# Feed-forward's depthwise convolution: nine taps shared out anew among four engines

## The diff under test

The sum of the nine taps now grows in PSUM: VectorE adds three taps in place to the bank that TensorE has left, and then a partial sum that Pool made. ScalarE multiplies two taps into `prod`, Pool multiplies one and adds both products to it in `part`. The GELU reads the bank. There are four banks for these sums instead of two, and TensorE takes one up again when its GELU is done; `hid` has three buffers, so tile i + 1 is expanded when VectorE is done with tile i - 2. `acc` is gone.

```diff
@@ -61,7 +61,10 @@
 HID = 4 * C
 NH = HID // P
 PE_TAPS = (0, 4, 8)
-DVE_TAPS = tuple(t for t in range(TAPS) if t not in PE_TAPS)
+ACT_TAPS, POOL_TAP = (1, 2), 3
+DVE_TAPS = (5, 6, 7)
+BANK_W = (2, 3, 6, 7)
+NHID = 3
 
 DI, DS, DTR = 2 * C, 16, 4
 GN = 16
@@ -1311,17 +1314,36 @@
         PS, ident, stream = T["PS"], T["ident"], T["stream"]
         xc, sq, xn = sb("xcf", [P, N]), sb("sqf", [P, N]), sb("xnf", [P, N])
         ln = LayerNorm(nc, T, sem, sb, "ln2_", stream, xn, T["ln2w"], T["ln2b"], xc, sq)
-        hid = sb("hid", [P, 2, A1, A1])
+        hid = sb("hid", [P, NHID, A1, A1])
         diag = sb("diag", [P, NH, len(PE_TAPS), P])
-        acc = sb("acc", [P, 2, N])
+        prod = sb("prod", [P, 2, len(ACT_TAPS), CH])
+        part = sb("part", [P, 2, CH])
         act_h = sb("act_h", [P, NH, N])
-        S = {n: sem("ff_" + n) for n in ("zero", "diag", "h_mm", "h_cp", "taps_mm", "dw", "gelu", "out", "added")}
+        S = {n: sem("ff_" + n) for n in ("zero", "diag", "h_mm", "h_cp", "taps_mm", "prod", "part", "dw", "gelu", "out",
+                                         "added")}
         TILES = [(b, k) for b in range(B) for k in range(NH)]
 
         with nc.Block() as block:
             @block.gpsimd
             def _(pool):
                 pool.memset(hid[:], 0.0).then_inc(S["zero"], 1)
+                for n in range(len(TILES) * NCH):
+                    i, c = divmod(n, NCH)
+                    k = TILES[i][1]
+                    p = part[:, n % 2, :]
+                    if c == 0:
+                        pool.wait_ge(S["h_cp"], (i + 1) * NCH)
+                    if n >= 2:
+                        pool.wait_ge(S["dw"], n - 1)
+                    pool.tensor_scalar(p.rearrange("p (h w) -> p h w", w=W),
+                                       rows(hid[:, i % NHID], c, POOL_TAP // 3, POOL_TAP % 3),
+                                       T["wdw"][:, k, POOL_TAP:POOL_TAP + 1], None, ALU.mult).then_inc(S["part"], 1)
+                    pool.wait_ge(S["prod"], 2 * n + 1)
+                    pool.wait_ge(S["part"], 3 * n + 1)
+                    pool.tensor_tensor(p, p, prod[:, n % 2, 0, :], ALU.add).then_inc(S["part"], 1)
+                    pool.wait_ge(S["prod"], 2 * n + 2)
+                    pool.wait_ge(S["part"], 3 * n + 2)
+                    pool.tensor_tensor(p, p, prod[:, n % 2, 1, :], ALU.add).then_inc(S["part"], 1)
 
             @block.tensor
             def _(pe):
@@ -1342,11 +1364,11 @@
                     n = i * NCH + c
                     if c == 0:
                         pe.wait_ge(S["h_cp"], (i + 1) * NCH)
-                    if n >= 2:
-                        pe.wait_ge(S["dw"], n - 1)
+                    if n >= len(BANK_W):
+                        pe.wait_ge(S["gelu"], n - len(BANK_W) + 1)
                     for j, t in enumerate(PE_TAPS):
-                        mm = pe.matmul(PS[:, 2 + n % 2, 0:CH], diag[:, TILES[i][1], j, :],
-                                       rows(hid[:, i % 2], c, t // 3, t % 3), start=(j == 0), stop=(j == len(PE_TAPS) - 1))
+                        mm = pe.matmul(PS[:, BANK_W[n % len(BANK_W)], 0:CH], diag[:, TILES[i][1], j, :],
+                                       rows(hid[:, i % NHID], c, t // 3, t % 3), start=(j == 0), stop=(j == len(PE_TAPS) - 1))
                     mm.then_inc(S["taps_mm"], 1)
 
                 def contract(b, c):
@@ -1366,8 +1388,8 @@
                 for i, (b, k) in enumerate(TILES):
                     for c in range(NCH):
                         if i + 1 < len(TILES):
-                            if c == 0 and i >= 1:
-                                pe.wait_ge(S["dw"], i * NCH)
+                            if c == 0 and i + 1 >= NHID:
+                                pe.wait_ge(S["dw"], (i + 2 - NHID) * NCH)
                             expand(i + 1, c)
                         taps(i, c)
                         if i == 2:
@@ -1383,19 +1405,42 @@
                 def copy(i, c):
                     n = i * NCH + c
                     act.wait_ge(S["h_mm"], n + 1)
-                    act.copy(hid[:, i % 2, 1 + RC * c:1 + RC * (c + 1), 1:1 + W],
+                    act.copy(hid[:, i % NHID, 1 + RC * c:1 + RC * (c + 1), 1:1 + W],
                              PS[:, n % 2, 0:CH].rearrange("p (h w) -> p h w", w=W)).then_inc(S["h_cp"], 1)
+
+                def products(n):
+                    i, c = divmod(n, NCH)
+                    k = TILES[i][1]
+                    if n >= 2:
+                        act.wait_ge(S["part"], 3 * (n - 1))
+                    for j, t in enumerate(ACT_TAPS):
+                        act.activation(prod[:, n % 2, j, :].rearrange("p (h w) -> p h w", w=W),
+                                       rows(hid[:, i % NHID], c, t // 3, t % 3), ACT.Copy, scale=T["wdw"][:, k, t:t + 1]
+                                       ).then_inc(S["prod"], 1)
+
+                def gelu(n):
+                    i, c = divmod(n, NCH)
+                    b, k = TILES[i]
+                    act.wait_ge(S["dw"], n + 1)
+                    if b == 1:
+                        act.wait_ge(S["out"], c + 1)
+                    act.activation(act_h[:, k, chunk(c)], PS[:, BANK_W[n % len(BANK_W)], 0:CH], ACT.Gelu
+                                   ).then_inc(S["gelu"], 1)
 
                 for c in range(NCH):
                     copy(0, c)
-                for i, (b, k) in enumerate(TILES):
-                    for c in range(NCH):
-                        if i + 1 < len(TILES):
-                            copy(i + 1, c)
-                        act.wait_ge(S["dw"], i * NCH + c + 1)
-                        if b == 1:
-                            act.wait_ge(S["out"], c + 1)
-                        act.activation(act_h[:, k, chunk(c)], acc[:, i % 2, chunk(c)], ACT.Gelu).then_inc(S["gelu"], 1)
+                act.wait_ge(S["h_cp"], NCH)
+                products(0)
+                for n in range(len(TILES) * NCH):
+                    if n + NCH < len(TILES) * NCH:
+                        copy(*divmod(n + NCH, NCH))
+                    if n + 1 < len(TILES) * NCH:
+                        if (n + 1) % NCH == 0:
+                            act.wait_ge(S["h_cp"], n + 1 + NCH)
+                        products(n + 1)
+                    if n >= 1:
+                        gelu(n - 1)
+                gelu(len(TILES) * NCH - 1)
 
             @block.vector
             def _(dve):
@@ -1418,17 +1463,14 @@
                     for c in range(NCH):
                         n = i * NCH + c
                         dve.wait_ge(S["taps_mm"], n + 1)
-                        if i >= 2:
-                            dve.wait_ge(S["gelu"], (i - 1) * NCH)
-                        a = acc[:, i % 2, chunk(c)].rearrange("p (h w) -> p h w", w=W)
-                        for j, t in enumerate(DVE_TAPS):
-                            other = PS[:, 2 + n % 2, 0:CH].rearrange("p (h w) -> p h w", w=W) if j == 0 else a
-                            ins = dve.scalar_tensor_tensor(a, rows(hid[:, i % 2], c, t // 3, t % 3),
-                                                           T["wdw"][:, k, t:t + 1], other, ALU.mult, ALU.add)
-                            if j < len(DVE_TAPS) - 1:
-                                ins.then_inc(step, 1)
-                                done += 1
-                                dve.wait_ge(step, done)
+                        a = PS[:, BANK_W[n % len(BANK_W)], 0:CH].rearrange("p (h w) -> p h w", w=W)
+                        for t in DVE_TAPS:
+                            dve.scalar_tensor_tensor(a, rows(hid[:, i % NHID], c, t // 3, t % 3),
+                                                     T["wdw"][:, k, t:t + 1], a, ALU.mult, ALU.add).then_inc(step, 1)
+                            done += 1
+                            dve.wait_ge(step, done)
+                        dve.wait_ge(S["part"], 3 * n + 3)
+                        ins = dve.tensor_tensor(a, a, part[:, n % 2, :].rearrange("p (h w) -> p h w", w=W), ALU.add)
                         ins.then_inc(S["dw"], 1)
                         if i == 2 and c >= 1:
                             add(0, c - 1)
```

## What the kernel has to compute

```python
def _ffn(xn_nchw, w_in, w_dw, w_out):
    h1 = jnp.einsum('bchw,oc->bohw', xn_nchw, w_in[:, :, 0, 0])
    h2 = lax.conv_general_dilated(h1, w_dw, window_strides=(1, 1), padding=((1, 1), (1, 1)),
             dimension_numbers=('NCHW', 'OIHW', 'NCHW'), feature_group_count=HID)
    h3 = jax.nn.gelu(h2, approximate=False)
    return jnp.einsum('bchw,oc->bohw', h3, w_out[:, :, 0, 0])
...
    xn2 = _layernorm(x_hwc, ln2_w, ln2_b).transpose(0, 3, 1, 2)
    x = x + _ffn(xn2, w_in, w_dw, w_out)
```

## Where the time went without the edit

| what | before |
|---|---|
| median of three runs | 1879.52 us |
| profiled execution: its time, its span | 1862.39 us, 1860.1 us |
| TensorE, VectorE, ScalarE, Pool busy over the span | 85%, 71%, 54%, 50% |
| VectorE's taps (L1426): first and last start | 1325.0 us, 1431.0 us |
| granted TensorE clock, 1325-1350, 1350-1375, 1375-1400, 1400-1425 us | 0.91, 0.91, 0.88, 1.00 |
| TensorE busy in those four stretches of 25 us | 17.75, 18.80, 23.16, 17.32 us |
| VectorE busy in them | 21.80, 20.32, 18.19, 23.68 us |
| Pool busy in them | 0 us |

### Its profile

One profiled execution on the slowest core, in us unless ns is written; L12 is line 12 of the kernel. 1 busy time (PEld: TensorE's weight loads), 2 busy tenths in 40 slices (PEclk: granted clock), 3 DMA queues, 4 the chain that ended last, 5 costly groups with the idle time before them and its releaser, 6 DMA issues. The chain is left out here.

```text
span 1860.1 us, 22033 instructions
## 1 busy us (share of the span) xinstructions
PE 1578.2 (85%) x7225; PEld 1215.8 (65%) x7225; DVE 1325.7 (71%) x2030; ACT 1006.3 (54%) x1530; POOL 928.5 (50%) x712
## 2 busy tenths in 40 slices
PE   7999598998998999899899989957787747777776
PEld 4587467887898889789888988845333314444442
DVE  4488576776876777677667768543678469999996
ACT  1233246676767676666756767731311546555555
POOL 3010648766965885687487667600000005555553
PEclk9999578998999999899989989979789558999999
DMA  0010000000000000000000000000000000000000
GB/s 27 4 21 0 1 0 1 1 1 13 1 1 14 1 1 1 14 1 1 14 1 1 1 14 1 1 13 0 0 1 0 0 0 1 1 1 1 1 0 26
DMA packets 7292, 8.31 MB, mean 4 GB/s; under 512 B 5908, under 2 KB 6168, under 8 KB 6680
## 3 DMA queue, kind: packets, MB, share of 16 engines
q1 hardware_dynamic: 7048, 5.88, 1.4%
q10 hardware_dynamic: 144, 1.18, 0.2%
HBM read 2.33 MB, written 1.18 MB: 2 GB/s over the span
## 5 line engine op out<-in xcount | busy, mean ns | idle before, releaser
L1048 POOL TENSOR_TENSOR hsum<-hsum,hi 128x768 f32<-128x768 f32 x252 | 463.6, 1840 | 134.0 <-ACT hi L847 102.5
L957 DVE TENSOR_TENSOR lo<-PS,hi 128x768 fp32r<-128x768 f32 x324 | 308.3, 951 | 127.9 <-ACT hi L847 126.2
L942 DVE TENSOR_REDUCE kmx<-PS 128x1 f32<-128x512 f32 (+1 forms) x540 | 331.9, 631 | 39.7 <-PE PS L700 35.3
L837 ACT ACTIVATE PS<-PS 128x768 f32<-128x768 f32 x324 | 258.5, 798 | 77.4 <-PE PS L724 77.3
L847 ACT CAST hi<-PS 128x768 fp32r<-128x768 f32 x324 | 259.3, 800 | 10.0
L723 PE MATMUL PS<-q_hl,k_hh 128*128 128x384 f32 x648 | 239.0, 369 | 26.4 <-DVE lo L957 25.1
L1750 POOL TENSOR_TENSOR hc<-h,cs 128x768 f32<-128x768 f32 x96 | 175.5, 1828 | 127.1 <-DVE h L1711 118.0
L724 PE MATMUL PS<-q_hm,k_l 65*128 65x384 f32 x648 | 228.0, 352 | 0.0
L740 PE MATMUL PS<-hi,vw 128*128 128x384 f32 x648 | 226.9, 350 | 0.0
L741 PE MATMUL PS<-lo,vw 128*128 128x384 f32 x648 | 226.3, 349 | 0.0
L700 PE MATMUL PS<-k_hh,q_hl 128*128 128x512 f32 (+1 forms) x540 | 221.6, 414 | 3.9 <-DVE kmx L942 2.1
(11 more groups left out here) (317 smaller groups left out, 2805.4 us busy)
## 6 DMA issues: line engine op xcount, KB each, us to landing
y<-y SPq DMA_DIRECT2D x6, 576.0 KB, 4.5
stream<-in_x ACTq DMA_DIRECT2D x1, 1152.0 KB, 5.2
out<-res SPq DMA_DIRECT2D x3, 384.0 KB, 2.3
nat_conv<-in_L_conv_wc SPq DMA_DIRECT2D x2, 144.0 KB
nat_in<-in_L_conv_w_in SPq DMA_DIRECT2D x2, 64.0 KB
nat_out<-in_L_conv_w_out SPq DMA_DIRECT2D x2, 64.0 KB
win<-in_L_conv_W_in SPq DMA_DIRECT2D x2, 64.0 KB
brow<-in_L_conv_b SPq DMA_DIRECT2D x6, 0.2 KB
```

The source lines that it names most:

```text
L837: act.activation(ps, ps, ACT.Exp).then_inc(S["pos"], 1)
L942: dve.tensor_reduce(kmx[:, g % 2, t, w:w + 1], PS[:, bank(("key", g, j)), 0:min(512, N - 512 * w)], AX.X, ALU.max).then_inc(S["kred"], 1)
L957: dve.tensor_tensor(lo[:, n % NLO, :, :], PS[:, BANK_S[n % 2]:BANK_S[n % 2] + 2, 0:CH], hi[:, n % NHI, :, :].bitcast(F32), ALU.subtract).t ...
L1048: pool.tensor_tensor(hsum[:, g % 2], before, hi[:, n % NHI].bitcast(F32), ALU.add).then_inc(S["acc"], 1)
```

## Expected

VectorE bounds the kernel before, TensorE after: 36 us for tiles 0 and 1, 26 for tile 2, 16 for tile 3 and 1 to fill make 79 instead of 107 us, hence 1838 us; range 1822 to 1862 us.

## Timing with the edit

New time over old: 0.9854, so faster.

| what | before | after |
|---|---|---|
| median | 1874.76 us | 1842.15 us (1837.99 to 1850.0) |
| ratio after / before | | 0.9854, interval 0.9811 to 0.9897 |
| span of the profiled execution | 1860.1 us | 1836.2 us |
| the layer: ScalarE's first copy (start) to the last residual addition (start) | 1313.5 to 1439.2, 125.7 us | 1313.6 to 1414.3, 100.7 us |
| last convolution sum finished | 1431.6 us | 1405.7 us |

The change made the kernel 1.5% faster; this ratio leaves out a slow execution of the kernel before (2415.2 us), which its median of four still counts. The traces of one execution each place the gain in the layer: 25.0 us there, with 0.1 us lost ahead of it and 1.0 us behind it.

The account below looks back on a forecast made before the run.

Parts of the forecast that it names:

- what bounds the kernel before: VectorE's six dependent taps take 3.8 us in each of 24 chunks, and it waits for TensorE at new tiles.
- VectorE's and ScalarE's new work: After the change, VectorE's three taps and one addition take about 2.5 us a chunk, ScalarE's work about 2.2 us.
- Pool's 2.7 us a chunk: Pool's one multiplication (0.51 us) and two additions (0.94 us each) take 2.4 us a chunk, 2.7 with hand-overs.
- TensorE becomes the limit: After the change, TensorE sets the pace: 2.97 us a chunk in tiles 0 and 1, 4.41 in tile 2.
- tile 2 pays TensorE's 4.41 us a chunk in full: Tile 2, with its contraction of 1.44 us a chunk on TensorE, runs at 4.41 us a chunk, 26 us in all.
- the tail: Contractions and residual additions after the loop, some 8 us, stay, since they wait for VectorE to be done.
- the ring that doesn't overlap: ScalarE's products, Pool's sum, VectorE's addition and GELU run serially: 5.7 us a chunk, about 1892 us; slower by over 2%: 0.04.

## Afterwards

### Why the prediction was right in its time and wrong in its limit

The prediction said 1838 us and a gain of 28 us; the median is 1842.15 us and the profiled span 23.9 us shorter. The direction and the size were right, but its limit was not: it had TensorE set the pace after the change, and Pool does. Two prices behind this were wrong, in opposite directions, and that they nearly cancel is luck.

**The main cause.** VectorE's six dependent taps, 3.8 us a chunk and idle at each new tile, no longer pace the layer. Pool does, at 3.51 us a chunk, started 4.8 us ahead of VectorE (1320.31 and 1325.15 us) and made to wait only once, for 0.4 us. The parts were measured both ways: the layer took 125.7 us before, 114.3 with the third buffer alone, 105.7 with everything but the third buffer, 100.7 with the whole change. So the moved taps (with their four banks) are worth 20.0 us alone and 13.6 on top of the buffers; the third buffer is worth 11.4 us alone and 5.0 on top of the taps. The two overlap: without the third buffer TensorE waited 2.63 and 3.13 us at two tiles, and the first of these waits did not delay Pool at all.

**Right: what bounds the kernel before.** That VectorE sets the pace, at 3.8 us a chunk, and waits for TensorE where a new tile begins is borne out: the two waits took 5.8 and 5.1 us, and the third buffer alone gave 11.4 us.

**Right: VectorE's and ScalarE's new work.** Three taps and an addition on VectorE were put at 2.5 us a chunk; they took 1.94 + 0.57. ScalarE's copy, two products and GELU were put at 2.2 us; they were busy 2.1 us a chunk (11.4 + 26.9 + 11.5 over 24). VectorE's taps cost 621 ns with their sum in PSUM, where they cost 619 with it in SBUF.

**Wrong: Pool's 2.7 us a chunk.** The prediction priced Pool's multiplication by its copy of the same size, 0.51 us, and the additions by a similar row of 0.94. The multiplication took 1.24 us, each addition 1.00, and the hand-overs bring the chunk to 3.51 us. This is the mis-sized term: 0.73 of the missing 0.8 us is the multiplication. A constant in place of the weight made it 1.17 us, a read of adjacent elements left it at 1.24. The first two ran while VectorE was idle and took 1.26 and 1.24, so they were not slowed by it; why the multiplication is longer than the copy stays open.

The Trainium skill (GPSIMD Engine Reference, Engine selection) calls one-input operations on Pool roughly line-rate and two-input ones about 2x slower than VectorE. Here the one-input multiplication (1.24 us) was slower than the two-input addition (1.00 us), so for this operation the measurement decides. Two-input additions of 384 columns took Pool 1.00 us and VectorE 0.57, 1.8 times, which agrees. For the additions the Trainium skill's accounting (GPSIMD Engine Reference, Elementwise — side-by-side cycle accounting) has about 2.6 cycles an element, an estimated 2.17 ns at its 1.2 GHz. The trace agrees: from 384 to 768 columns Pool's tensor_tensor went from 1.00 to 1.84 us, 2.19 ns an element.

**Wrong: TensorE becomes the limit.** The prediction had TensorE pace the first three of the four tiles. With one tap less on TensorE the layer took 100.8 us, as long as with all three; with Pool's tap and one addition left out it took 95.2. The limit is Pool, at 24 x 3.51 us.

**Wrong: tile 2 pays TensorE's 4.41 us a chunk in full.** The prediction added up each tile's slowest engine. TensorE did take 4.41 us a chunk there. But it needs only 2.97 us in the tiles before, so it was ahead when tile 2 began: its taps for the first chunk were done at 1361.3 us, and VectorE started on that chunk at 1363.5. In the tile this lead, under one chunk of the four that the banks allow, was used up, and VectorE waited for TensorE four times (1.14, 1.43, 1.43 and 0.59 us). Pool went on at 3.5 us a chunk, because it may work up to two chunks ahead of VectorE in its two buffers. It was close: the buffer that it took at 1387.46 us had come free at 1387.05, and with less work on Pool TensorE's limit comes next: in the kernel that took 95.2 us VectorE's chunks followed TensorE's 4.41 us through tile 2. Take the third buffer of the expanded map away and TensorE's lead is lost: Pool starts every 4.41 us in tile 2, waits 5.5 us in all instead of 0.4, and the layer is 5.0 us longer.

**Why the sum came out all the same.** Predicted for the convolution: 2 x 18 + 26 + 16 + 1 = 79 us. Measured: 1325.15 to 1405.67, 80.5 us, which is 24 x 3.51 = 84.2 from Pool's start at 1320.3, plus the 0.4 that Pool waited and 0.7 for VectorE's last addition, less the 4.8 us by which Pool started ahead of VectorE. Pool's higher price is nearly made up by the tile that cost less than forecast and by this earlier start, which the prediction did not have; nothing in it ties these to each other. The rest of the difference is 1 us behind the layer and 1 us more in the tail, which the prediction took to stay: 8.6 instead of 7.6 us from the last sum to the last addition's start. TensorE waited 5.95 instead of 3.34 us ahead of its last sixteen matrix instructions, and they took 7.88 us at a mean granted clock of 0.68 instead of 6.85 us at 0.78.

**Not seen: the ring that doesn't overlap.** The prediction's strongest way to a slower kernel was a chain of waits without overlap: products, Pool's sum, VectorE's addition and the GELU one after the other, 5.7 us a chunk. It took 3.51: VectorE's addition and the GELU lie inside Pool's next 3.51 us.

### What to carry to other kernels

Price an operation on an engine by a row of that operation, and where there is none, let the price range above every neighbour: here Pool's multiplication (1.24 us) took longer than both its copy (0.51) and its addition (1.00). When engines have buffers between them, compare their totals over the whole loop and the lead that the engines have when a slow stage begins, since the sum of each stage's slowest engine counts stages that a lead hides. Measure two parts of a change alone and together before dividing a gain between them: here 20.0 and 11.4 us made 25.0.

### What the runs showed of the hardware

Multiplying 128 x 384 float32 by one weight a partition took Pool 1.24 us, while it copied as many elements to fp32r in 0.51 us and added two such maps in 1.00 us. VectorE's multiply-adds in place in PSUM took as long as into SBUF (621 and 619 ns), and Pool's additions lay between 990 and 1005 ns beside them.

The windows of the changed kernel's trace show a third thing. Each line has the stretch and its length in us, then the busy us (and instructions) of TensorE, its weight loads, VectorE, ScalarE and Pool, and then TensorE's granted clock as a share of full speed (0.98, 1.00, 1.00):

```profile
1325.00:1350.00 25.00, 25.00 (x67) 11.26 (x66) 19.91 (x33) 16.84 (x33) 22.53 (x22) 0.98 0.00 1
1350.00:1375.00 25.00, 23.97 (x66) 10.48 (x66) 16.84 (x30) 13.20 (x30) 22.81 (x23) 1.00 0.00 1
1375.00:1400.00 25.00, 25.00 (x75) 11.84 (x73) 19.78 (x35) 11.94 (x25) 22.96 (x22) 1.00 0.00 0
```

Before, the clock was 0.91, 0.91 and 0.88 in these stretches, with the lower level, 1.2 GHz, after each wait of 5.4 us at a tile (0.51 on average from 1349.4 to 1353.6): six tap instructions took 4.17 and 3.48 us after these two waits and 2.21 in the other chunks but the first. After the change TensorE was busy nearly throughout, and they took 2.21 us in every chunk but the first.
